# Token choice by TensorE-spread score rows with one comparison per pair, and first feed-forward steps inside the last context chain of the first attention

## What was changed

Token choice: x comes by two queues and its scores are made in four parts; TensorE spreads the scores of a sample over the partitions by a transpose of a broadcast column; VectorE compares each pair of tokens once (a mask of 0 and 1 with its row sum, for later tokens alone), TensorE counts down the columns of the mask with a vector of -1, and the one-hot test compares a shifted position with both. Rounding the feed-forward weights goes from GpSimd (nine passes) to ScalarE (six passes). First attention: the layer statistics are finished by GpSimd in 2 x 22 links, the first part between the groups of the last sample, and the first normalisations, turns and hidden products of the feed-forward stand inside the last context chain; 12 warm-up products ahead of the feed-forward are gone. Second attention: the last samples' gate steps have banks of their own and are put between the last context steps, and the last normalisation is done by VectorE.

```diff
@@ vector: token choice
+            def dots(n):
+
+                dve.wait_ge(x_loaded[n], 16)
+                for k in range(8 * n, 8 * n + 8):
+                    ins = dve.tensor_tensor_reduce(x_prod[k % 8], x_all[:, k, :], tok_w[:, :], 1.0, 0.0,
+                                                   ALU.mult, ALU.add, tok_score[:, k:k + 1])
+                ins.then_inc(dots_done, 1)
+                dve.wait_ge(dots_done, n + 1)
+                dve.tensor_scalar(tok_score[:, 8 * n:8 * n + 8], tok_score[:, 8 * n:8 * n + 8], tok_b[:, :], None,
+                                  ALU.add).then_inc(scores_ready, 1)
+
+            def compare(i):
+
+                dve.wait_ge(row_psum, i // 2 * 2 + 2)
+                need(dve, counted, i - MASKS + 1)
+                row = row_banks[i // 2 % len(row_banks)][:, i % 2 * N:i % 2 * N + N]
+                m = above16[i % MASKS]
+                dve.scalar_tensor_tensor(m[:, 0:N], row, tok_score[:, 2 * i:2 * i + 1], later[:, :], ALU.is_gt, ALU.mult,
+                                         accum_out=above[:, 2 * i:2 * i + 1])
+                dve.scalar_tensor_tensor(m[:, N:N + 128], row[:, 128:N], tok_score[:, 2 * i + 1:2 * i + 2], later[:, 0:128],
+                                         ALU.is_gt, ALU.mult, accum_out=above[:, 2 * i + 1:2 * i + 2]).then_inc(compared, 1)
+
+            def choose_rows(i):
+
+                dve.wait_ge(counted, i + 1)
+                dve.wait_ge(picked, i + 1)
+                for t in range(2):
+                    ins = dve.tensor_scalar(onehot[:, i % 2, t, :], iota_rel[:, t, :], above[:, 2 * i + t:2 * i + t + 1],
+                                            count_banks[i % 2][:, t:t + 1], ALU.subtract, ALU.is_equal)
+                ins.then_inc(onehot_ready, 1)
...
+            dots(0)
+            dots(1)
+            compare(0)
+            compare(1)
+            dots(2)
+            compare(2)
+            choose_rows(0)
+            compare(3)
+            choose_rows(1)
...
+            for i in range(4, 8):
+                compare(i)
+                choose_rows(i - 2)
+                pick_stats(i - 4)
...
-            def pick_step(i, par):
...
-                        k = 2 * i + t
-                        row = score_rows[:, bass.ds(i * N, N)]
-                        me = tok_score[:, bass.ds(k, 1)]
-                        dve.tensor_scalar(cmp_junk[4 * par + 2 * t][:, 0:N], row, me, None, ALU.is_gt, ALU.add,
-                                          accum_out=above[:, bass.ds(k, 1)])
-                        ins = dve.scalar_tensor_tensor(cmp_junk[4 * par + 2 * t + 1][:, 0:N], row, me, earlier[:, t, :],
-                                                       ALU.is_equal, ALU.mult, accum_out=ties[:, bass.ds(k, 1)])
-                    ins.then_inc(compared, 1)
-                    dve.wait_ge(compared, i + 1)
-                    dve.tensor_tensor(rank[:, bass.ds(2 * i, 2)], above[:, bass.ds(2 * i, 2)], ties[:, bass.ds(2 * i, 2)],
-                                      ALU.add).then_inc(rank_ready, 1)
-                if real(i - 3):
-                    dve.wait_ge(resid_ready, i)
-                    tile_stats(i - 2).then_inc(stats_done, 1)
...
+            for i in range(9, B + 4):
                 if real(i):
...
-            dve.wait_ge(rows_loaded, 16 * 4)
-            staged(dve, pick_step, (0, 3), B, 4)
+                    compare(i)
+                if real(i - 2):
+                    choose_rows(i - 2)
+                pick_stats(i - 4)
@@ tensor: token choice
+            def spread(i):
+
+                pe.wait_ge(scores_ready, i // 4 + 1)
+                need(pe, compared, (i - ROWS_AHEAD) // 2 * 2 + 2)
+                bank = row_banks[i // 2 % len(row_banks)]
+                for t in range(2):
+                    ins = pe.transpose(bank[:, i % 2 * N + 128 * t:i % 2 * N + 128 * t + 128],
+                                       tok_score[:, 2 * i + t:2 * i + t + 1].to_broadcast([128, 128]), ident[:, :])
+                ins.then_inc(row_psum, 1)
+
+            def count(i):
+
+                pe.wait_ge(compared, i + 1)
+                need(pe, onehot_ready, i - 1)
+                m, out = above16[i % MASKS], count_banks[i % 2]
+                pe.matmul(out[:, 0:1], m[:, 0:128], minus16[:, :], start=True, stop=True)
+                pe.matmul(out[:, 1:2], m[:, 128:N], minus16[:, :], start=True, stop=False)
+                pe.matmul(out[:, 1:2], m[:, N:N + 128], minus16[:, :], start=False, stop=True).then_inc(counted, 1)
...
+            for i in range(8):
+                spread(i)
+            for i in range(B + 1):
+                if real(i):
+                    count(i)
+                if i % 2 and real(i + 8):
+                    spread(i + 7)
+                    spread(i + 8)
+                if real(i - 1):
+                    pick(i - 1)
@@ scalar: weights
+            def w_round(w, inv):
+
+                act.activation(w.bitcast(I32), w, ACT.Copy, scale=inv).then_inc(wq_step, 1)
...
+            w_round(w1q[:, 0, :], w_inv[:, 0:1])
+            pick_move(10)
+            w_round(w1q[0:DB, 1, :], w_inv[0:DB, 0:1])
+            pick_move(11)
+            w_round(w2_store[:, :], w_inv[:, 1:2])
+            pick_move(12)
+            act.wait_ge(wq_step, 3)
+            act.activation(w1q[:, 0, :], w1q[:, 0, :].bitcast(I32), ACT.Copy).then_inc(wq_step, 1)
+            pick_move(13)
+            act.activation(w1q[0:DB, 1, :], w1q[0:DB, 1, :].bitcast(I32), ACT.Copy).then_inc(wq_step, 1)
+            pick_move(14)
@@ gpsimd: weights, statistics
-                qchain(pool.tensor_scalar(w, w, w_inv[0:rows, m:m + 1], -127.0, ALU.mult, ALU.max))
-                qchain(pool.tensor_scalar(w, w, 127.0, MAGIC, ALU.min, ALU.add))
-                qchain(pool.tensor_scalar(o, w, MAGIC, None, ALU.subtract))
...
+            def norm_link(part, n):
+
+                lo, hi = ((2, 2 * B - 2), (2 * B - 2, 2 * B + 2))[part]
+                cols = slice(lo, hi)
...
+                ins.then_inc(norms_step, 1)
+                if n == NORM_LINKS - 1:
+                    pool.wait_ge(norms_step, (part + 1) * NORM_LINKS)
+                    pool.sem_inc(norms_done, 1)
...
             for b in range(B):
                 for g in range(GROUPS):
                     pool_sums(b, g)
                     if g == 1 and b + 1 < B:
                         pre_norm(b + 1)
+                    if b == B - 1:
+                        for n in range(NORM_LINKS * g // GROUPS, NORM_LINKS * (g + 1) // GROUPS):
+                            norm_link(0, n)
@@ vector: end of the first attention
-
-            dve.wait_ge(resid_added, 2 * B)
-            finish_stats(2)
             def ffn_norm(i, par):
+                if isinstance(i, int) and i in (0, B - 2):
+                    dve.wait_ge(norms_done, 1 if i == 0 else 2)
...
+            for b in range(B + 1):
+                for g in range(GROUPS):
+                    if real(b):
+                        dve_sums(b, g)
+                    after_sums(b, g)
+                    if b == B and g == 2:
+                        for n in range(2):
+                            ffn_norm(n, n)
+                        dve.wait_ge(ctx_psum, 2 * B - 2)
+                        for n in range(2):
+                            ins = dve.memset(hq[n][:, :, KEEP:WIDE], 0.0)
+                        ins.then_inc(hq_blank, 1)
@@ tensor: end of the first attention
-            pe.wait_ge(wq_step, 9)
+            def ffn_step(i, par):
+
+                if not isinstance(i, int) or i > 0:
+                    ffn_turn(i, par)
+                    ffn_hidden(i, par)
+                ffn_out(i, par)
...
+            for b in range(B + 1):
+                for g in range(GROUPS):
+                    if real(b):
+                        score_group(b, g)
+                    after_scores(b, g)
+                    if b == B and g == 2:
+                        pe.wait_ge(smax_done, B * DUOS)
+                        pe.wait_ge(wq_step, 6)
+                        ffn_turn(-1, 1)
+                    if b == B and g == 5:
+                        ffn_hidden(0, 0)
+                    if b == B and g == 11:
+                        ffn_turn(0, 0)
             pe.wait_ge(hq_blank, 1)
-            ffn_step(-1, 1)
-            warm_up(12)
+            pe.wait_ge(exp_done, B * DUOS)
             staged(pe, ffn_step, (1, 1))
@@ vector: end of the second attention
+            def last_norm():
+
...
+                dve.tensor_tensor(s, mE, mO, ALU.add)
+                dve.tensor_tensor(d, mE, mO, ALU.subtract)
...
-            for b in range(B + 5):
+            for b in range(B):
...
+            route(TAIL)
+            ctx1_divide(B - 1)
+            route(B - 3)
+            norm4(B - 2)
+            add_out1(B - 1)
+            last_norm()
+            norm4(B - 1)
+            for b in range(B - 2, B + 1):
+                route(b)
@@ tensor: end of the second attention
```

(154 more changed lines are left out.)

230 lines of the change are left out of this document (110 added, 120 removed).

## What the kernel has to compute

```python
h = tok(x, w, b)      # x (16, 256, 192): scores = x @ w + b; top_k keeps k = round(0.7 * 256) = 179 rows, best first
h = h + attn0(layernorm(h))   # 12 heads of 16: score = tanh(q[t] + k[s]) @ ws + bs, softmax, @ v, Wo
h = h + ffn0(layernorm(h))    # weights rounded to 8 bits, 192 -> 768, gelu, rounded; 768 -> 192, rounded
h = h + attn1(layernorm(h))   # x rounded by one scale for all; softmax with 2^z approximated from bits
h = h + moe(layernorm(h))     # 16 experts, argmax of logits = t @ Wg.T + bg, gelu between two 192 x 192 products
# top_k order: the place of a token is the number of tokens with a larger score, plus the earlier ones of equal score
```

## Baseline

| | before |
|---|---|
| median of 3 runs (range) | 1512.04 us (1503.38 to 1518.61) |
| profiled execution: its time; its span | 1516.4 us; 1514.7 us |
| TensorE busy | 1168.0 us (77%) |
| VectorE busy | 1129.3 us (75%) |
| ScalarE busy | 999.4 us (66%) |
| GpSimd busy | 874.8 us (58%) |
| mean granted clock of TensorE | 0.924 |
| 272 tanh of the first attention (L832) | 688.9 us busy, 33.6 us idle before them |

### One profiled run, no edit

The page is one execution under the profiler, slowest core; times in us unless marked ns, Lnnn a source line. Parts: engine busy times, 40 slices in busy tenths (PEclk is TensorE's granted clock), DMA queues, the critical chain, the costliest instruction groups (busy, mean ns, idle before and its releaser), DMA issues. The chain is left out here.

```text
span 1514.7 us, 39127 instructions
## 1 busy us (share of the span) xinstructions
PE 1168.0 (77%) x16095; PEld 880.4 (58%) x16097; DVE 1129.3 (75%) x2178; ACT 999.4 (66%) x917; POOL 874.8 (58%) x934
## 2 busy tenths in 40 slices
PE   0556788887787778877788759857999999998397
PEld 0344556655565556655565539844666666765296
DVE  6979799988999898988989865762466677564243
ACT  0029999999999999999999957732244333442142
POOL 4709788888878788788888782450012222113354
PEclk9789999999999999999999999985699999997599
DMA  7899998000000000000000010000000100001252
GB/s 207 305 361 359 359 349 282 4 2 2 2 2 2 2 2 2 2 2 2 2 2 2 2 49 16 0 1 0 2 1 9 58 17 14 11 16 37 77 149 64
DMA packets 76072, 105.16 MB, mean 69 GB/s; under 512 B 6383, under 2 KB 73752, under 8 KB 75906
## 3 DMA queue, kind: packets, MB, share of 16 engines
q1 hardware_dynamic: 66488, 91.59, 18.3%
q0 software_dynamic: 4640, 6.65, 1.3%
q10 hardware_dynamic: 4780, 4.55, 1.2%
HBM read 20.42 MB, written 83.87 MB: 69 GB/s over the span
## 5 line engine op out<-in xcount | busy, mean ns | idle before, releaser
L832 ACT ACTIVATE work<-work 128x2864 f32<-128x2864 f32 (+1 forms) x272 | 688.9, 2579 | 33.6 <-DVE work L426 32.9
L426 POOL TENSOR_TENSOR work<-shared 128x1253 f32<-128x1253 f32 (+1 forms) x272 | 611.8, 2261 | 133.5 <-PE psum L1587 125.7
L1587 PE MATMUL psum<-work,ws_place 128*32 128x179 f32 x8640 | 398.5, 326 | 164.8 <-ACT work L832 164.7
L426 DVE TENSOR_TENSOR work<-psum,shared 128x1611 f32<-128x1611 f32 (+3 forms) x288 | 486.5, 1722 | 0.6
L1587 PEld LDWEIGHTS psum<-work,ws_place 128*32 128x32 f32 x8640 | 261.7, 112 | 274.1 <-ACT work L832 213.3
L1756 PE MATMUL psum<-shared 32*64 32x179 f32 (+1 forms) x1728 | 146.2, 374 | 8.1 <-DVE shared L1361 8.1
L703 POOL TENSOR_TENSOR tsum<-tstats 128x4 f32<-128x4 f32 x16 | 3.6, 225 | 224.0 <-DVE tstats L1273 224.0
L1756 PEld LDWEIGHTS psum<-shared 32*64 32x64 f32 (+1 forms) x1728 | 82.8, 162 | 58.2 <-issue 38.1
L1139 DVE SCALAR_TENSOR_TENSOR p_sb<-psum,bs_col,s_top 128x358 f32<-128x358 f32 x144 | 82.1, 570 | 43.9 <-PE psum L1600 30.7
L1367 DVE TENSOR_SCALAR pt_region<-pt_region 128x1074 uint32<-128x1074 uint32 x48 | 34.6, 721 | 100.1 <-ACT pt_region L892 100.1
L821 ACT ACTIVATE pt_region<-psum,bs_neg 128x512 f32<-128x512 f32 x144 | 95.4, 663 | 1.6 <-PE psum L1600 1.5
(11 more groups left out here) (318 smaller groups left out, 2039.3 us busy)
## 6 DMA issues: line engine op xcount, KB each, us to landing
xs_dram<-pad_row SPq DMA_DIRECT2D x23, 3088.0 KB, 27.4
pt_region<-xs_dram ACTq DMA_DIRECT2D x19, 193.0 KB
pt_region<-xs_dram SPq DMA_DIRECT2D x19, 193.0 KB, 2.4
work<-in_x SPq DMA_DIRECT2D x4, 768.0 KB, 10.6
xs_dram<-pad_row SPq DMA_DIRECT2D x1, 2895.0 KB, 26.9
pt_region<-scores_dram SPq DMA_DIRECT2D x4, 512.0 KB, 5.2
work<-in_L_ffn_W2T SPq DMA_DIRECT2D x1, 1536.0 KB
work<-in_L_ffn_W1T SPq DMA_DIRECT2D x1, 1536.0 KB
```

The source lines that it names most:

```text
L426: ins = eng.tensor_tensor(dst[:, a * KEEP:e * KEEP].rearrange("p (u s) -> p u s", s=KEEP), k[:, h * KP:h * KP + KEEP].unsqueeze(1).to_broa ...
L832: act.activation(a, a, ACT.Tanh).then_inc(tanh_done, 1)
L1587: ins = pe.matmul(bank_s[p % 2][32 * quad:32 * quad + 32, at:at + KEEP], ws_place[:, j, :], arg_slot(n)[:, u * KEEP:(u + 1) * KEEP], start ...
```

## Forecast, written ahead of the run

Three stretches were taken as bound by one chain each (token choice by VectorE), the middle by ScalarE's tanh staying as it is; 37 + 14 + 12 = 63 us off 1512 us gives 1449 us, between 1430 and 1473 us.

## Timing with the edit

The edit saved 3.6% of the run time.

| | before | after |
|---|---|---|
| median of 4 runs (range) | 1514.99 us (1503.38 to 1518.61) | 1460.55 us (1448.74 to 1462.46) |
| ratio after to before | | 0.9643, 95% interval 0.9577 to 0.9708 |
| profiled execution: its time; its span | 1516.4 us; 1514.7 us | 1448.74 us; 1446.8 us |

The change makes the kernel 3.6% faster, 54.4 us by the medians. The execution whose trace is read here is the shortest one after the change; the three others took 1460.19 to 1462.46 us, and where those 12 us lie is seen in the sixth experiment.

A forecast was written before the change was run, and what follows sets the result against it.

The forecast's parts named there:

- Token choice, predicted 37 us: Start of the kernel, bound by VectorE: first attention should start near 75 us instead of 112, 37 us less.
- the 35 that were estimated: Token choice: sixteen steps shrink from about 62 us to 35.
- the estimated 2.2: Token choice: one step falls from 13 VectorE instructions, 3.5 us, to 8, one of half width, 2.2 us.
- take part of the gain back: Token choice: TensorE, with more to do per step and a granted clock of 0.67 in places, returns part; no size given.
- End of the first attention, predicted 14 us: Last tanh into feed-forward: serial statistics and two table loads leave the path, first hidden products and gelu beside context chain; 14 us.
- End of the second attention, predicted 12 us: Gate of the last samples, one chain up to 1440 us: interleaved and with a shorter normalisation it loses 12 us.
- The rival, a half clock through the feed-forward without the warm-up products (1530 us): Feed-forward: TensorE keeps a half clock, doubling steps of some 5 us, about 1530 us; slower by over 1% given 0.02.

The follow-up runs named there:

- the sixth experiment: The kernel after, unchanged, run once more beside the one with the clearing a round later: 1458.19 us, ratio 0.9644; its traced execution took 1460.22 us.

## Afterwards

### Why the prediction was right in its direction and range, and which term was mis-sized

The prediction added up three savings (token choice 37 us, end of the first attention 14, end of the second 12) to 63 us; 54.4 were measured, 1514.99 to 1460.55 us. The main cause is token choice, the largest of the three. Built alone into the kernel before, the new choice (with the weights rounded on ScalarE) took 1478.54 us against 1517.46, 38.9 us less (ratio 0.9777, 0.9694 to 0.9859).

**Token choice, predicted 37 us: it held.** The first tanh of the first attention starts at 76.75 us instead of 115.29 (the prediction put it at 112), 38.5 us earlier. The 771.15 us between first and last tanh are the same in both traces, so the 38.5 us reach the end of the first attention whole, and with the choice alone they reached the end of the kernel. The reason given, that VectorE's passes and GpSimd's rounding hold this stretch up, was tested on each of the two. With 32 comparing passes of 256 added to the new kernel the first tanh came 12.48 us later for 14.0 us of added work; with the rounding put back on GpSimd it came 11.83 us later, 4.5 of them inside the choice and 7.3 in layer statistics behind it that the old rounding did not touch. In the kernel before, a sample took 3.0 us of VectorE once the rounding was over (87.64 to 90.68 us) and 10.2 us at worst beside it (57.02 to 67.17), where steps that otherwise take 0.16 and 0.51 us took 3.58 and 4.38, beside GpSimd's passes of 4.34 and 4.10:

```profile
58.40 4.34 POOL L609 TENSOR_SCALAR w_store<-w_store,w_inv 128x1152 f32<-128x1152 f32 x1
...
58.83 3.58 DVE L1057 TENSOR_TENSOR rank<-above,ties  x1
...
62.83 4.10 POOL L610 TENSOR_SCALAR w_store<-w_store 128x1152 f32<-128x1152 f32 x1
...
62.86 4.38 DVE L1066 TENSOR_SCALAR shared<-iota_keep,rank 128x179 f32<-128x179 f32 x2
```

A third part is the earlier start: the first comparison runs at 19.21 us instead of 37.46, without the trip of the scores through DRAM. From there to the last statistics of the choice it was 62.4 us and is 43.6. Of the 43.6 some 10.9 are scores and constants that VectorE worked ahead of its first comparison in the kernel before, so the sixteen samples themselves take about 33 us, near the 35 that were estimated. A sample without a wait takes 1.77 us, not the estimated 2.2, and TensorE, which was expected to take part of the gain back, cost VectorE 1.8 us of waiting in all.

**End of the first attention, predicted 14 us: 10.2.** The stretch from the last tanh to the table load behind the feed-forward fell from 114.99 to 104.80 us. The gelu does start inside the context chain, 7.2 us behind the last tanh. The term left out that the products put between the context steps stand in the chain's own way: VectorE waits 4.51 us for the third context product, which is queued behind hidden products on TensorE, and waited 0.96 us before. The 3.6 us more are about what is missing; this is read from the two traces, and no run took these products out. A part of the gain has a cause that the prediction did not name: in the kernel before, clearings on GpSimd held up the last statistics as well, twice by some 2 us, and the new kernel works these statistics elsewhere:

```profile
899.93 2.66 POOL L672 MEMSET work<- 128x3072 f32 x1 [2.29 <-DVE stats L1040]
...
900.36 2.26 DVE L1086 TENSOR_SCALAR mean<-mean 128x36 f32<-128x36 f32 x1
...
903.26 2.65 POOL L674 MEMSET work<- 128x3072 f32 x1
...
904.05 1.90 DVE L1095 TENSOR_SCALAR newt<-newt 128x36 f32<-128x36 f32 x1
```

**End of the second attention, predicted 12 us: the term that was mis-sized.** Its own stretch, from the last score move to the first move of the experts, fell by more, from 52.80 to 37.63 us. Net, however, the new tail is worth only some 2 us, not clear of the spread: without it the kernel took 1462.64 us (1454.64 to 1468.57), with it 1460.55 (1448.74 to 1462.46). The prediction summed the tail as if nothing ahead of it moved.

The new code also puts GpSimd's 2.67-us clearing of an expert tile one round earlier, beside two small VectorE copies on which the next products of TensorE depend. The copies last 3.25 and 3.36 us instead of 0.17 and 0.32, TensorE idles 4.04 us, 1.00 with the clearing a round later, and its granted clock falls: it was 0.50, the lower of its two levels (1.2 GHz), for 10.8 us behind the wait in one trace and 16.5 in another, 6.4 with the clearing a round later. The last two rounds took 49.0 us in one trace of the new kernel and 54.6 in another, 41.4 in the kernel before and 44.4 with the clearing moved. Moving the clearing alone back by one round gave 1448.19 us against 1458.19 on the same chip. So some 10 us of loss ahead of the tail are shown to come from the clearing's place; how they divide between the longer wait (3.0 us) and the lower clock is not shown. With the clearing moved the tail is worth some 14 us (1462.64 to 1448.19, measured on two chips; 0.9671 and 0.9580 of the kernel before beside each), and the sum of 63 us is met: the kernel is 67.5 us below the kernel before, 1515.66. The 12 us in the sum thus came out as 2 because two effects of one edit oppose each other. That the total still lies inside the range owes something to luck: a loss of 10 us was not foreseen, and the choice and the tail's own stretch happened to give 1.5 and 3.2 us more than forecast.

The Trainium skill's page "SBUF — State Buffer", section "Who interferes with whom", says that VectorE in its two-port modes, which copies and tensor-scalar steps can enter, contends with GpSimd for a shared pair of ports, which one holds for a whole instruction while the other "fully blocks". The traces agree: the copy and the clearing end together at 1293.4 us, and with GpSimd rounding weights a tensor-scalar step that otherwise takes 0.18 us took 4.10, as long as the pass beside it. In the records the copy starts 0.56 us ahead of the clearing, so which of them claimed the ports first can't be read from them.

**The rival, a half clock through the feed-forward without the warm-up products (1530 us), did not come.** The granted clock from the last tanh to the end of the feed-forward was 1.00, 0.96 before. Ahead of its first products for the feed-forward TensorE used to idle 10.88 us; now its longest wait in the whole stretch is 2.65 us. That this is why the clock held is argued from the traces: no run left out the warm-up products alone.

What stays open: why the rounds behind the clearing differ between executions of the same kernel (49.0 and 54.6 us), beyond the lower clock that stands longer in the second trace; why the clock falls there at all with the clearing moved, behind waits of 1.00 and 0.51 us; and how the 2.6 us by which the first tanh came later in the second trace arose.

### What to carry to other kernels

Where one engine sets the pace of a stretch, as VectorE did here (14.0 us of added passes cost 12.48), fewer passes pay nearly in full, provided that the engine which takes over the work has time to spare in the same stretch; look at the waits for it, 1.8 us here. A change at the end of a stage also moves the fillers of other engines: list every GpSimd instruction that the edit shifts, and see what VectorE does beside it in the new place. The trace before the change already showed such collisions, in the choice and behind the first attention. A longer wait of TensorE in a chain can cost more than itself: here 3.0 us of it came with a loss of 10.0, so read the granted clock of the stretch behind it too.

### What was not expected of the hardware

A clearing of 2.67 us on GpSimd, which reads nothing, lengthens a VectorE copy of 128 x 3 numbers from 0.17 to 3.25 us, and costs the kernel 10.0 us. Eighteen products of 32 rows behind it took 2.38 us, 1.79 with the clearing elsewhere, and 1.35 a round earlier at a granted clock of 1.00. Behind the 4.04 us of idle time the granted clock of one trace was 0.50 for 16.5 us. The page "TensorE: Matmul & The Clock Gate" of the Trainium skill, section "What's actually happening", tells of a clock of two levels, 1.2 and 2.4 GHz, the lower one for an idle engine. This trace agrees on the levels and on the fall behind idle time; with the clearing moved the clock also stood at 0.50 for 6.4 us, behind waits of only 1.00 and 0.51 us.
